# TensorE's own-logit matmuls of a graph attention layer moved behind the four sums of a quad

## The diff under test

TensorE makes all four sums of a quad first and then the own logits of the quad two ahead. The wait for the second scaling before `node_rows` is dropped; the third sum waits for the same count.

```diff
-                    for m in range(2):
+                    for m in range(4):
                         sums(q, m)
                     if ahead(last, p, 2):
-                        pe.wait_ge(s_scaled, q.number * 2 + 2)
                         node_rows(after, after_tiles)
-                    for m in range(2, 4):
-                        sums(q, m)
                     if ahead(last, p, 3):
                         transposes(quad(i, shift, special, last, p + 3))
```

## The computation

```python
xl = (x @ W).reshape(n, H, C)                    # H = 8 heads, C = 32
a_src = jnp.einsum('nhc,hc->nh', xl, att_src)
a_dst = jnp.einsum('nhc,hc->nh', xl, att_dst)
logits = jax.nn.leaky_relu(a_src[src] + a_dst[dst], NEG_SLOPE)
seg_max = jax.ops.segment_max(logits, dst, num_segments=n)
ex = jnp.exp(logits - seg_max[dst])
denom = jax.ops.segment_sum(ex, dst, num_segments=n)
alpha = ex / denom[dst]
msgs = xl[src] * alpha[:, :, None]
out = jax.ops.segment_sum(msgs, dst, num_segments=n).reshape(n, H * C) + bias
```

## The kernel as it stood

| | before |
|---|---|
| time, median of 3 runs (lowest to highest) | 2483.11 us (2479.78 to 2483.23) |
| profiled execution, its own time | 2485.48 us |
| its span | 2483.7 us |
| PE matmul busy | 2249.5 us (91%) |
| PE weight loads busy | 1784.9 us (72%) |
| DVE busy | 1801.0 us (73%) |
| ACT busy | 1501.9 us (60%) |
| POOL busy | 1666.4 us (67%) |
| idle of POOL before the gathers (1564) | 495.2 us, 414.9 us of it released by "issue" |
| TensorE clock granted, mean | 0.948 |

### Profiler output for the unedited kernel

One profiled execution on the slowest core, in us unless ns is written; L12 is line 12 of the kernel. 1 busy time (PEld: TensorE's weight loads), 2 busy tenths in 40 slices (PEclk: granted clock), 3 DMA queues, 4 the chain that ended last, 5 costly groups with the idle time before them and its releaser, 6 DMA issues. The chain is left out here.

```text
span 2483.7 us, 66747 instructions
## 1 busy us (share of the span) xinstructions
PE 2249.5 (91%) x12527; PEld 1784.9 (72%) x12528; DVE 1801.0 (73%) x5281; ACT 1501.9 (60%) x4518; POOL 1666.4 (67%) x1810
## 2 busy tenths in 40 slices
PE   6799999999999999999999999989989894699998
PEld 5676767667777776677777767767667673689997
DVE  7676767677777787776766667778777778866666
ACT  5656666667656665566666666666666662255554
POOL 6777777777777777777777777777777775532220
PEclk9889999999999999999999999899999996599999
DMA  7444444444444444444444444444444440010001
GB/s 205 119 112 122 119 123 123 123 127 124 113 110 110 111 111 110 110 110 110 110 111 110 111 109 111 121 123 123 122 122 124 122 120 23 2 42 16 30 16 45
DMA packets 123164, 254.84 MB, mean 103 GB/s; under 512 B 32168, under 2 KB 72390, under 8 KB 122950
## 3 DMA queue, kind: packets, MB, share of 16 engines
q0 software_dynamic: 75200, 211.53, 31.2%
q1 hardware_dynamic: 34190, 27.98, 3.9%
q10 hardware_dynamic: 13560, 13.07, 1.7%
HBM read 239.44 MB, written 13.01 MB: 102 GB/s over the span
## 5 line engine op out<-in xcount | busy, mean ns | idle before, releaser
L856 POOL DMA_INDIRECT ed_rows<-xl_dram,ed_idx x1564 | 1485.5, 950 | 495.2 <-issue 414.9
L1385 PE MATMUL bank<-ed_rows,ed_hot 128*128 128x264 f32 x3224 | 1005.9, 428 | 105.1 <-DVE acc L1192 100.1
L1192 DVE TENSOR_TENSOR acc<-acc,bank 128x264 f32 x1612 | 689.3, 428 | 228.0 <-issue 128.8
L1385 PEld LDWEIGHTS bank<-ed_rows,ed_hot 128*128 128x128 f32 x3224 | 543.2, 197 | 313.6 <-DVE acc L1192 191.5
L1186 DVE TENSOR_TENSOR ed_rows<-ed_rows,bank 128x512 f32<-128x512 f32 (+1 forms) x806 | 543.7, 675 | 178.5 <-issue 99.7
L973 ACT COPY ed_hotT<-bank 128x512 f32<-128x512 f32 x403 | 236.3, 586 | 663.7 <-PE bank L1356 663.7
L1374 PEld LDWEIGHTS bank<-node_logit,ed_hotT 128*128 128x128 f32 x3224 | 455.5, 193 | 194.3 <-issue 167.6
L1374 PE MATMUL bank<-node_logit,ed_hotT 128*128 x3224 | 504.8, 269 | 27.9 <-issue 12.2
L986 ACT ACTIVATE ed_apart<-iota_row,dst_loc 128x128 f32<-128x128 f32 x1612 | 515.3, 394 | 3.6
L1356 PE MATMUL bank<-ident,ed_hot 128*128 128x128 f32 x1612 | 258.6, 286 | 7.4 <-ACT ed_hot L990 7.3
L990 ACT ACTIVATE ed_hot<-ed_apart 128x512 f32<-128x512 f32 x403 | 253.8, 630 | 12.8
(11 more groups left out here) (277 smaller groups left out, 1942.9 us busy)
## 6 DMA issues: line engine op xcount, KB each, us to landing
ed_rows<-xl_dram SPq DMA_DIRECT2D x3072, 1.0 KB
ed_rows<-xl_dram,ed_idx POOLq DMA_INDIRECT x1564
ed_key_exp<-in_x ACTq DMA_DIRECT2D x47, 256.0 KB
xl_dram<-acc SPq DMA_DIRECT2D x6, 924.0 KB
out<-ex_res SPq DMA_DIRECT2D x6, 896.0 KB
fr_xin<-in_x SPq DMA_DIRECT2D x5, 896.0 KB, 7.5
ex_w_in<-in_L_ffn_W SPq DMA_DIRECT2D x2, 512.0 KB, 4.2
ex_res<-in_L_ffn_W SPq DMA_DIRECT2D x2, 512.0 KB, 6.6
```

Of the source, the lines that this page charges most:

```text
L856: nc.gpsimd.indirect_dma_start(out=rows[:, m, :], out_offset=None, in_=xl_dram, in_offset=bass.IndirectOffsetOnAxis(ap=idx[:, m:m + 1], ax ...
L1192: V.tensor_tensor(into, into, bank[m % 2][:, 0:ROW], ALU.add).then_inc(s_added, 1)
L1385: nc.tensor.matmul(bank[m % 2][:, 0:ROW], hot[:, q.ring % U, m, :], rows_of(q)[:, row, :], start=True, stop=True).then_inc(s_sum, 1)
```

## A guess before measuring

GpSimd's gathers were taken to set the edge phase's pace, TensorE close behind. A 0.4 us stall against 0.33 us idle per quad bounded the loss at 40 us; partly hidden, 10 us was taken, giving 2493 us, range 2479 to 2525.

## On the chip

Change in run time: +2.7%.

| | before | after |
|---|---|---|
| median of 4 runs | 2483.17 us (2479.78 to 2483.44) | 2547.96 us (2546.89 to 2553.79) |
| ratio, 95% interval | | 1.0269 (1.0251 to 1.0288) |
| profiled execution: its time, its span | 2485.48, 2483.7 us | 2547.52, 2545.6 us |
| PE matmul busy | 2249.5 us (91%) | 2226.9 us (87%) |
| DVE busy | 1801.0 us (73%) | 1822.4 us (72%) |

A forecast was written before the change was run, and what follows sets the result against it.

The forecast's parts named there:

- the 10 us forecast: Edge phase: 0.025 us lost per quad, nearly all in stretches where ScalarE and TensorE have side work.
- The step that failed: Behind TensorE's sums: transposes come 0.4 us later per quad, and with them ScalarE's copy and next exponentials.
- the bound of 40 us: Edge phase: the most the change could cost, 403 quads x 0.1 us.
- The path through ScalarE: Behind the transposes: ScalarE's copy and next exponentials also come later, by the same 0.4 us.
- TensorE's unfilled stall: Before third and fourth sums: TensorE stands 0.3 and 0.1 us, 0.4 us per quad against 0.33 us idle.
- GpSimd sets the pace: Edge phase: a gather each 1.25 us, four per quad; with unfed quads, others have about 4.88 us per quad.
- VectorE's wait for gathered rows: On VectorE: 112 us of waiting in all, time in which a late engine catches up, hiding part of the stall.
- The other side: Sums 2 and 3 end 0.8 us earlier, freeing buffers: 2470 us; faster by over 0.2% had chance 0.14.

## Looking back

### Why the prediction was wrong

The prediction was 2493 us, 2479 to 2525, slower being the likeliest. The kernel took 2547.96 us: right in direction, and the loss of 65 us was six times the 10 us forecast and outside the range.

- **The main cause.** The own logits of a quad come too late for VectorE. VectorE's first small operation on a quad's logits needs them, and in VectorE's order it stands ahead of the adds that empty the two banks of the sums. In the changed kernel it waited for them 154.1 us in 221 of 403 quads; before, no such wait showed. The next sums wait for those adds, and the next own logits stand behind these sums: a loop of TensorE and VectorE that took 20.26 us for four quads, 5.07 each. With that wait alone moved two small operations later (which leaves out the right own logits), the changed kernel took 2500.6 us, 47 us of 66 less; the same edit in the kernel before took 2480.79 us, no change. With the own logits one place earlier, between the third and the fourth sum, it took 2491.33 us, 57 us less, and the wait for them was 13.4 us.
- **The step that failed.** "The transposes behind then come later by the same 0.4 us, and with them ScalarE's copy and its next exponentials." That followed only what stands behind the moved matmuls on TensorE, and not who reads them. The own logits end 3.79 us after the quad's first sum starts, where it was 2.56, and their reader was left out. So the largest term of the sum was missing, and the bound of 40 us (403 quads by 0.1 us of TensorE's time) was no bound: the loss was 65 us. The path through ScalarE that was named isn't seen to lose: VectorE's waits for ScalarE's exponentials went from 76.8 to 67.1 us.
- **TensorE's unfilled stall.** The forecast had TensorE stand 0.3 us before the third sum and 0.1 us more before the fourth. Measured: 0.32 us before the third, and the two sums then took 1.44 us in place of 1.14, so 0.3 us before the fourth, three times the forecast. Against that the own logits themselves took 0.96 us in place of 1.30, where the forecast had the work unchanged. The stall was real, but it isn't the main cost: without the four idle transposes at a quad's end the changed kernel took 2550.52 us, no less, and the kernel with the own logits between the third and fourth sum keeps the 0.32 us and lost 10 us in all. From 800 to 1300 us the run without idle transposes made 390 gathers against 385 (400 before), so a smaller part there can be TensorE's time.
- **GpSimd sets the pace.** Right before the change, and nearly so after it in turns of four quads: 20.05 us before, 20.09 after (medians), where 16 gathers take 20.0. What the forecast didn't price is the fifth quad that 12 of the turns have and that GpSimd doesn't feed. To hold GpSimd's pace the others must make it up at 4.5 us per quad: one such turn and the one behind it took 40.1 us for nine quads. A loop of 5 us per quad cannot do that. Turns with a fifth quad went from 22.4 to 25.5 us on average and the turns behind them from 18.5 to 19.9, 54 of the 61 us, and GpSimd then stood before gathers until sums had freed a buffer (4.69 us behind that turn). The forecast took VectorE's wait for gathered rows, 112.2 us, as time in which a late engine catches up. It was used up: 1.6 us of it are left in the changed kernel.
- **The other side.** The third and fourth sum did end earlier, 3.00 us after the first sum starts (1344.50 - 1341.50) where it was 3.55 us (1308.11 - 1304.56), 0.55 us and not the 0.8 forecast. No gain came of it: GpSimd's waits for sums before its gathers were 59.2 us in 169 cases before, 0.35 us each and so little above the 0.30 us that lies between any two gathers, and 77.5 us in 101 cases after.
- **One waiting operation holds what is behind it.** The trace of the changed kernel shows it: two of VectorE's adds, at 1340.92 and 1341.54 us, belong to sums that had ended by 1339.73, and run only once VectorE's first operation of the next quad, at 1340.56, has had its own logits. The Trainium skill, "PSUM — Partial Sum Buffer", section "Engine vs sequencer instructions", says that the queues of ScalarE, VectorE and GpSimd are strict FIFO (first in, first out). The trace agrees: a wait placed ahead of unrelated adds delayed them all, here by 1.2 us and more. With one more such wait added to the kernel before, and nothing else changed, it took 2618.02 us in place of 2479.82.
- **What stays open.** With the wait out of the way, 19 us remain, largely in the stretch from 200 to 700 us (388 gathers where there were 397), where TensorE also makes the attention products. That TensorE is short of time there was argued, not shown: filling its gap with the transposes brought 4 to 6 us back, but none of them in that stretch, and with the own logits between the third and the fourth sum the stretch had its 397 gathers again although the stall before the third sum stood. Where that kernel's own 10 us lie is open too.

### What to carry to other kernels

Before moving work on an engine, follow it to its reader on the other engine, and look at what stands behind the reader in that engine's order: the distance between producer and reader counted in iterations ("two quads ahead") says less than the time between them in the trace. Where two engines pass work back and forth, write down the loop once around with durations and compare it with the time per iteration; filler between two halves of such a loop is cheap if it is itself part of what the other engine waits for next. An average per quad hides where the time is short: over most turns the longer loop cost almost nothing, and 54 of 61 us fell on the turns that had to catch up. So ask of a pipeline not only whether it keeps the pace of the slowest engine, but whether it can still go faster after a turn with extra work.

### What was not expected of the hardware

- The changed kernel was granted more clock while TensorE had more gaps. From 800 to 1300 us the granted clock was 1.00, with 449.94 us busy; before, 0.98 with 468.34 us. Full speed is the level of 2.4 GHz. Without the idle transposes it was 0.96 in the stretch from 1300 to 1800 us. No run isolates the reason.
- The own logits took less time in the changed kernel. The eight matmuls of a quad took 0.96 us in the quad shown and 1.30 us before; all 3,224 are 397.4 us of busy time against 504.8. Before, the weight loads also stood idle for 194.3 us ahead of them, 167.6 us of it with no releaser other than issue; after, 27.3 us. In both traces TensorE's sequencer computes the tiles' addresses at this line. Standing behind all four sums isn't needed for it: between the third and the fourth sum, without the wait for the second scaling ahead of them, they took 401.6 us in all. That this wait in front of the arithmetic kept the sequencer from running ahead fits with the numbers, but no run put back the wait alone.
